# Graph attention and multi-head attention on 64 graphs: first-layer attention terms from Wh rows instead of from the input, and a new order of steps

## The edit

S and its set-up (W a, on VectorE) go. When ScalarE has made the head of a WH tile, VectorE multiplies the tile, still in PSUM, by each of the two halves of a and sums along the row: two instructions a tile, four a graph. The first residual is added in place in x1, the transposed output has two buffers, and the pipeline is one pass shorter, with a new order of steps on every engine. Of the reordering the diff below shows TensorE, ScalarE and VectorE; removed lines of the two latter are left out.

```diff
 
-PJ_ORDER = (("PV0", 5), ("PV1", 5), ("ZT", 2), ("WH0", 2), ("V0", 4), ("WH1", 2), ("V1", 4), ("Q0", 3), ("K0", 3),
-            ("AT0", 2), ("WO0", 5), ("WO1", 5), ("AT1", 2), ("Q1", 3), ("K1", 3), ("OB", 3), ("S", 1))
-PASSES_BEHIND = 6
+PJ_ORDER = (("K0", 3), ("WO0", 5), ("WO1", 5), ("AT0", 2), ("AT1", 2), ("Q1", 3), ("WH0", 1), ("WH1", 1), ("K1", 3),
+            ("OB", 3), ("PV0", 4), ("ZT", 1), ("PV1", 4), ("V0", 3), ("V1", 3), ("Q0", 2))
+PASSES_BEHIND = 5
 
 
...
         w_lo = {m: sb(f"w_lo_{m}", [P, KC, D], F16) for m in names}
-        wa = sb("wa", [P, KC, 2], F32)
-        wa_parts = sb("wa_parts", [P, KC, 2, 2], F16)
-        wa_hi, wa_lo = wa_parts[:, :, 0, :], wa_parts[:, :, 1, :]
+        a_rows = sb("a_rows", [P, 2, D], F32)
...
         o_parts = sb("o_parts", [P, 2, RT * D], F16)
-        ot = sb("ot", [P, 2, RT, KC, P], F16)
+        ot = [sb(f"ot{i}", [P, 2, RT, KC, P], F16) for i in range(2)]
...
                 need_product(sp, "WH1", g - 2)
-                need_product(sp, "S", g - 2)
                 sp.dma_start_transpose(h0t[g % 2][:].rearrange("p t r c q -> p (t r c) q"),
                                        h_parts[0][:].rearrange("p t n -> p (t n)")).then_inc(h0t_landed[g % 2], 16)
...
-                need(pool, y_done, 2 * (g - 2))
-                pool.tensor_tensor(x1[g % 3][:, r, :], mixed[:, r, :], x_in[g % 2][:, r, :], ALU.add).then_inc(x1_done, 1)
+                pool.tensor_tensor(x1[g % 3][:, r, :], x1[g % 3][:, r, :], x_in[g % 2][:, r, :], ALU.add).then_inc(x1_done, 1)
 
...
                     need_evicted(pool, f"PV{r}", g)
-                need(pool, ot_landed, 16 * g)
+                if g:
+                    pool.wait_ge(ot_landed[(g - 1) % 2], 16 * ((g - 1) // 2 + 1))
...
 
-            def attention_terms(g):
-                pe.wait_ge(h0t_landed[g % 2], 16 * (g // 2 + 1))
-                if g == 0:
-                    pe.wait_ge(wa_lo_done, 1)
-                dst, t = take_pj("S", g), h0t[g % 2]
-                for r in range(RT):
-                    both, heads = dst[:, 4 * r:4 * r + 4], dst[:, 4 * r:4 * r + 2]
-                    pe.matmul(both, t[:, 0, r, 0, :], wa_parts[:, 0, :, :], start=True, stop=False)
-                    for c in range(KC):
-                        pe.matmul(heads, t[:, 1, r, c, :], wa_hi[:, c, :], start=False, stop=False)
-                    for c in range(1, KC):
-                        last = pe.matmul(both, t[:, 0, r, c, :], wa_parts[:, c, :, :], start=False, stop=(c == KC - 1))
-                last.then_inc(pj_ready, 1)
-
             def spread_terms(g):
 
-                need_evicted(pe, "S", g)
+                pe.wait_ge(s_done, 4 * (g + 1))
                 if g == 0:
                     pe.wait_ge(ident_ready, 1)
                 dst = take_pj("ZT", g)
...
 
             def project_o(g, r):
-                pe.wait_ge(ot_landed, 16 * (g + 1))
-                rows_times_weight(f"WO{r}", g, r, ot, "o")
+                pe.wait_ge(ot_landed[g % 2], 16 * (g // 2 + 1))
+                rows_times_weight(f"WO{r}", g, r, ot[g % 2], "o")
...
                 if live(i - 5):
                     project_o(i - 5, 1)
                 if live(i - 2):
+                    mix_rows(i - 2, 0)
                     mix_rows(i - 2, 1)
                 if live(i - 3):
                     project_qk(i - 3, "q", 1)
+                if live(i - 1):
+                    project_wh(i - 1, 0)
+                    project_wh(i - 1, 1)
+                if live(i - 3):
                     project_qk(i - 3, "k", 1)
                 if i == 3:
                     sum_out_bias()
-                if live(i - 1):
-                    attention_terms(i - 1)
+                if live(i - 4):
+                    probs_times_v(i - 4, 0)
+                if live(i - 1):
+                    spread_terms(i - 1)
+                if live(i - 4):
+                    probs_times_v(i - 4, 1)
+                if live(i - 3):
+                    scores(i - 3, 1)
+                    project_v(i - 3, 0)
+                    project_v(i - 3, 1)
+                if live(i - 2):
+                    project_qk(i - 2, "q", 0)
...
                 mixed_rows = product(f"AT{r}", g)
-                need(act, x1_done, 2 * (g - 1) + r + 1)
-                act.activation(mixed[:, r, :], mixed_rows, ACT.Prelu, scale=1 / WS ** 2,
+                need(act, y_done, 2 * (g - 2))
+                act.activation(x1[g % 3][:, r, :], mixed_rows, ACT.Prelu, scale=1 / WS ** 2,
                                alpha=LEAK).then_inc(pj_free[bank(f"AT{r}", g)], 1)
...
+                if live(i - 4):
+                    exps(i - 4, 3, 1)
+                if live(i - 3):
+                    qk_head(i - 3, "q", 0)
+                if live(i - 4):
                     p_head(i - 4, 2)
                 if live(i - 1):
                     normalise(0, i - 1, 0)
+                if live(i - 3):
+                    qk_head(i - 3, "k", 0)
                 if live(i - 1):
                     normalise(0, i - 1, 1)
                 if i == 1:
                     weight_head("gat")
                     weight_head("q")
                 if i == 2:
                     weight_head("k")
                     weight_head("v")
                     weight_head("o")
                 if live(i - 4):
+                    p_head(i - 4, 3)
+                if live(i - 3):
+                    exps(i - 3, 0, 0)
+                    exps(i - 3, 0, 1)
                 if live(i - 2):
+                    mix_leaky(i - 2, 0)
+                    mix_leaky(i - 2, 1)
+                if live(i - 3):
+                    p_head(i - 3, 0)
+                    exps(i - 3, 1, 0)
+                    exps(i - 3, 1, 1)
+                    qk_head(i - 3, "q", 1)
+                if live(i - 1):
+                    wh_head(i - 1, 0)
+                if live(i - 3):
+                    p_head(i - 3, 1)
+                if live(i - 2):
+                    normalise(1, i - 2, 0)
+                    normalise(1, i - 2, 1)
+                if i == 2:
+                    bv_head()
+                if live(i - 1):
+                    wh_head(i - 1, 1)
+                if live(i - 3):
+                    qk_head(i - 3, "k", 1)
+                if live(i - 1):
+                    z_leaky(i - 1)
+                    z_exp(i - 1)
+                    p0_scaled(i - 1)
+                if live(i - 3):
+                    exps(i - 3, 2, 0)
+                    v_head(i - 3, 0)
+                    exps(i - 3, 2, 1)
+                    exps(i - 3, 3, 0)
+                    v_head(i - 3, 1)
...
-            def s_sums(g):
-                need_product(dve, "S", g)
-                need_product(dve, "ZT", g - 1)
-                need(dve, z_leaky_done, g)
-                dve.tensor_reduce(s_terms[:], pj[:, bank("S", g), 0:4 * RT].rearrange("p (r part s) -> p r s part", part=2, s=2),
-                                  AX_X, ALU.add).then_inc(pj_free[bank("S", g)], 1)
+            def row_dots(g, r):
+
+                dve.wait_ge(wh_hi_done, 2 * g + r + 1)
+                if g == 0:
+                    dve.wait_ge(a_loaded, 16)
+                if r == 0:
+                    need(dve, z_leaky_done, g)
+                    need(dve, z_exp_done, g)
+                for s in range(2):
+                    need(dve, s_done, 4 * g + 2 * r + s - 1)
+                    dve.scalar_tensor_tensor(out=dot_terms[:, s, :], in0=pj[:, bank(f"WH{r}", g), :], scalar=1.0,
+                                             in1=a_rows[:, s, :], op0=ALU.mult, op1=ALU.mult,
+                                             accum_out=s_terms[:, r, s:s + 1]).then_inc(s_done, 1)
...
 
-            def attention_vectors():
-                dve.wait_ge(w_loaded["gat"], 16)
-                dve.wait_ge(a_loaded, 16)
-                for c in range(KC):
-                    for s in range(2):
-                        if c:
-                            dve.wait_ge(wa_summed, 2 * (c - 1) + s + 1)
-                        dve.scalar_tensor_tensor(out=wa_prod[:, s, :], in0=w_raw["gat"][:, c, :], scalar=WS, in1=a_rows[:, s, :],
-                                                 op0=ALU.mult, op1=ALU.mult, accum_out=wa[:, c, s:s + 1]).then_inc(wa_summed, 1)
-
-            def wa_remainder():
-                dve.wait_ge(wa_hi_done, 1)
-                dve.tensor_tensor(wa_lo, wa[:], wa_hi, ALU.subtract).then_inc(wa_lo_done, 1)
-
             def scale_biases():
...
+                if live(i - 2):
+                    stats_of(1, i - 2, 0)
+                    stats_of(1, i - 2, 1)
+                    norm_terms(1, i - 2)
+                if i == 2:
                     scale_biases()
                     weight_remainder("k")
                     weight_remainder("v")
                     weight_remainder("o")
                     bv_remainder()
+                if live(i - 1):
+                    row_dots(i - 1, 0)
```

(238 more changed lines are left out.)

## The program it belongs to

```python
h = relu(layernorm(x))                       # layer 0: one head, additive terms
Wh = h @ W                                   # 512 x 512
s_i, s_j = Wh @ a[:512, 0], Wh @ a[512:, 0]  # one number for each row, twice
e = leaky(s_i[:, :, None] + s_j[:, None, :])
attention = softmax(where(adj > 0, e, -9e15), axis=1)
x = x + leaky(attention @ Wh)

h = relu(layernorm(x))                       # layer 1: 8 heads of 64
q, k, v = h @ Wq + bq, h @ Wk + bk, h @ Wv + bv
attn = softmax(where(adj > 0, q k^T / 8, -1e9))
x = x + relu(concat(attn @ v) @ Wo + bo)
```

## Baseline

| | before |
|---|---|
| median of 3 runs | 2329.18 us |
| the profiled execution's own time | 2329.82 us |
| span of the profiled execution | 2328.0 us |
| mean granted TensorE clock | 0.993 |
| TensorE (PE) busy | 2260.9 us, 97% |
| VectorE (DVE) busy | 1290.7 us, 55% |
| ScalarE (ACT) busy | 1568.6 us, 67% |
| GpSimd (POOL) busy | 1646.5 us, 71% |

### One profiled run, no edit

The page is one execution under the profiler, slowest core; times in us unless marked ns, Lnnn a source line. Parts: engine busy times, 40 slices in busy tenths (PEclk is TensorE's granted clock), DMA queues, the critical chain, the costliest instruction groups (busy, mean ns, idle before and its releaser), DMA issues.

```text
span 2328.0 us, 60540 instructions
## 1 busy us (share of the span) xinstructions
PE 2260.9 (97%) x21900; PEld 1481.6 (64%) x21900; DVE 1290.7 (55%) x5147; ACT 1568.6 (67%) x4040; POOL 1646.5 (71%) x1225
## 2 busy tenths in 40 slices
PE   2999999999999999999999999999999999999996
PEld 1666666666666666666666666666666666666664
DVE  4555655555556556556556456456556555555553
ACT  3767667667667677676676676676676676676662
POOL 4677777676776776776776776776777777777762
PEclk8999999999999999999999999999999999999998
DMA  5576786776667677677677767767767767767654
GB/s 167 113 152 137 153 152 137 150 151 144 146 148 149 140 155 145 139 153 148 141 151 153 141 147 152 146 145 150 149 137 154 153 136 154 154 136 149 147 112 107
DMA packets 1023688, 337.14 MB, mean 145 GB/s; under 512 B 971424, under 2 KB 987808, under 8 KB 1023392
## 3 DMA queue, kind: packets, MB, share of 16 engines
q1 hardware_dynamic: 1023392, 333.27, 69.0%
HBM read 56.37 MB, written 33.55 MB: 39 GB/s over the span
## 4 chain that ended last, share of the span: by engine, by line
PE 93%; POOL 2%; issue 1%; DVE 1%; DMA 1%; ACT 1%; SPq 0%; POOLq 0%; DVEq 0%; ACTq 0%
PE pj L427 28%; PE pj L428 28%; PE pj L429 28%; PE lg L513 8%; PE pj L468 1%; DMA x_in<-in_x_dram 1%; DMA ot<-o_parts 1%; PE pj L456 1%; POOL p_parts L365 1%; PE pj L458 0%; POOL o_parts L376 0%; POOL x L360 0%; DVE y_out L874 0%; POOL o_parts L372 0%; DVE stats L765 0%
## 5 line engine op out<-in xcount | busy, mean ns | idle before, releaser
L660 ACT ACTIVATE p_exp<-scores_neg,negmax 128x256 f32<-128x256 f32 x1024 | 507.8, 498 | 268.4 <-DVE negmax L829 265.1
L365 POOL TENSOR_TENSOR p_parts<-p_exp,p_parts 128x1024 f16<-128x1024 f32 x256 | 546.5, 2135 | 21.7 <-ACT p_parts L669 21.6
L360 POOL TENSOR_TENSOR x<-mixed,x_in 128x512 f32<-128x512 f32 x128 | 160.1, 1272 | 360.1 <-DVE y_out L858 347.5
L829 DVE CUSTOM_DVE_ANT_0 scores_neg<-lg,mask 128x256 f32<-128x256 f32 x1024 | 387.2, 420 | 0.4 <-issue 0.3
L756 DVE TENSOR_TENSOR wh_lo<-pj,wh_hi 128x512 f16<-128x512 f32 x128 | 87.8, 686 | 388.8 <-ACT wh_hi L602 388.8
L345 POOL TENSOR_TENSOR h_parts<-hn,h_parts 128x1024 f16<-128x1024 f32 x128 | 272.8, 2131 | 10.3
L427 PE MATMUL pj<-h1t,w_hi_q 128*128 128x256 f16 x1024 | 279.2, 273 | 0.9 <-DMA h1t<-h_parts 0.8
L429 PE MATMUL pj<-h1t,w_lo_q 128*128 128x256 f16 x1024 | 279.1, 273 | 0.0
L428 PE MATMUL pj<-h1t,w_hi_q 128*128 128x256 f16 x1024 | 279.1, 273 | 0.0
L427 PE MATMUL pj<-h1t,w_hi_k 128*128 128x256 f16 x1024 | 279.1, 273 | 0.0
L429 PE MATMUL pj<-h1t,w_lo_k 128*128 128x256 f16 x1024 | 279.1, 273 | 0.0
(11 more groups left out here) (115 smaller groups left out, 6283.3 us busy)
## 6 DMA issues: line engine op xcount, KB each, us to landing
x_in<-in_x_dram SPq DMA_DIRECT2D x64, 512.0 KB, 4.2
out_dram<-y_out SPq DMA_DIRECT2D x64, 512.0 KB, 5.1
adj_in<-in_adj_dram SPq DMA_DIRECT2D x64, 256.0 KB, 3.3
pt<-p_parts SPq DMA_TRANSPOSE x256, 3.9
p_exp<-in_L_gnn_W_dram SPq DMA_DIRECT2D x1, 1024.0 KB, 7.5
scores_neg<-in_L_gnn_Wq_dram SPq DMA_DIRECT2D x1, 1024.0 KB, 10.4
maskt<-mask SPq DMA_TRANSPOSE x64, 2.5
h0t<-h_parts SPq DMA_TRANSPOSE x64, 4.4
```

The costliest lines, as they stand in the source:

```text
L360: pool.tensor_tensor(x1[g % 3][:, r, :], mixed[:, r, :], x_in[g % 2][:, r, :], ALU.add).then_inc(x1_done, 1)
L365: pool.tensor_tensor(p_parts[k % 2][:, 1, :], p_exp[:, k % 2, :, :].rearrange("p j n -> p (j n)"), p_parts[k % 2][:, 0, :], ALU.subtract). ...
L660: last = act.activation(p_exp[:, k % 2, s, :], scores_neg[:, k % 2, s, :], ACT.Exp, bias=negmax[:, k % 2, s:s + 1], scale=-1.0, accum_out= ...
L829: last = dve.tensor_tensor_reduce(out=scores_neg[:, k % 2, s, :], in0=lg[:, k % 2, j, r * N:(r + 1) * N], in1=mask[g % 4][:, r, :], scale= ...
```

## Expected

TensorE, busy 97% of the span, was taken to set the pace: 2329 - 26 (S) - 4 (fill and drain) + 1 (scattered waits) = 2300 us, with 8 chances in 10 for 2278 to 2342.

## Measured

Run time went up by 1.6%.

The changed kernel takes 2366.26 us, the median of 4 runs (2362.50 to 2369.21), against 2328.98 us before: 1.016 of it, with a 95% interval of 1.0145 to 1.0174. It is slower by 37 us where 29 us less had been forecast.

What follows compares the result with a forecast made beforehand.

Steps and rivals of the forecast that it cites:

- S holds TensorE for 0.41 us a graph, 26 us in all: On TensorE's stream: removing S's matmuls saves 0.41 us a graph, 26 us in 64 graphs.
- VectorE carries the row dots off the path: On VectorE: four row dots a graph cost 177 us in all, bringing it to about 1465 us, 64%, off the path.
- fill and drain together give 4 us: At the run's start and end: WH comes first and the pipeline is a pass shorter, saving 4 us.
- The order seems just to allow it; I add 1 us for scattered waits: Between WH1 and ZT: a head, two dots and their queue just fit beside K1 and PV0; 1 us added.
- The way to the other side: ScalarE or VectorE about 1 us late at second WH tile, TensorE waits before ZT: 64 us more; slower by over 0.2%: 0.21.

## Review

### Why the prediction was wrong

The main cause of the 37 us is the order in which SyncE issues transfers, a part of the reordering that the prediction didn't weigh. The changed kernel issues the load of x, the load of adj and the store of y, 1.25 MB, within about 2 us ahead of the transpose of h1; in the pass shown they had stood 9 us behind the mask's transpose, which waited for GpSimd. That transpose of h1 then lands in 7.8 us instead of 4.3, and TensorE stands before Q0. Issuing it also holds SyncE's queue for 4.9 us instead of 1.9 (medians), so the transpose of o goes out 1.2 us after its parts are ready, and TensorE stands before WO. With only these three transfers moved to other places of the same queue, the changed kernel took 2305.78 us, 60 us less, and 0.9903 of the kernel before.

- That S holds TensorE for 0.41 us a graph, 26 us in all: right. With the transfers moved, two graphs lie 34.70 us apart, against 35.10 before. It was not to be had in the old order alone: there, S cut to 2 of 16 matmuls gave 9.8 us where its matmuls' starts add up to 22.
- That VectorE carries the row dots off the path: right. They took 689 ns each, and with dots of an eighth of the length the kernel took 2367.01 us, no less than with whole ones. VectorE's volume was underestimated, 1540 us instead of 1465, since a residual addition that the forecast left as it was went from 673 to 1270 ns. That did not set the time: with the three transfers moved it took 1374 ns, in the faster kernel.
- That fill and drain together give 4 us: wrong in sign. TensorE's first WH starts 9 us sooner, but the sixth graph's Q0 comes 3.3 us later and the drain is 4.2 us longer. In the fill the 21.1 us of waiting for S's vectors became 16.6 us for the first transposed h, 4.1 us more before later WHs and 4.5 us before the first Q0. In the drain TensorE waits 5.4 us before PV instead of 2.1, and 8.5 us before WO instead of 7.9. With the transfers moved the fill is still 1.2 us longer and the drain 4.5 us; in the other runs of the new order the fill was from 2.6 us shorter to 2.1 us longer. What lengthens them was not tried.
- "The order seems just to allow it; I add 1 us for scattered waits": this is the step that failed. It checked one tight place, ZT behind the second WH tile, and no other. ZT waited twice, 9.8 us in all, and Q0 behind the h1 transpose in most graphs. In place of the 1 us the steady passes lost 58 us that the order of the transfers alone took away (2066.00 - 2007.74, from the sixth graph's first Q0 matmul to the last's). Counted from start to start of the matmuls, 40 of them lie ahead of Q0, in 40 graphs, and 14 ahead of WO, in 20. 3 more are matmuls of Q in two stretches of 3.4 us in which the granted clock was 0.50 (1.2 GHz), each behind a wait of over 2 us.
- The way to the other side was priced at 2364 us, and 2366.26 us came, but by another mechanism: the number is chance, since ZT hardly waited.

Why so few microseconds of landing cost so much can be worked out. By the traces (medians over the steady passes), the transpose is issued 13.0 us after AT1's last start, 11.5 before: ScalarE ends h1's normalising 0.7 us later, and GpSimd, which made a remainder of the probabilities p ahead of h1's parts before too, now makes the mask there as well, 1.93 us. Q0 is due 20.4 us after AT1's last start, so a landing has 7.4 us. With 5.1 to 6.0 us it is nearly always in time; at 7.1 some graphs are late, and at 7.8 most are. The kernel before left 9.3 us (issued at 11.5, Q0 at 20.8) for a landing of 4.3. The change so spent 1.9 us of this slack ahead of any transfer, 1.5 by making h1's parts later and 0.4 by taking S out of the stream, and 3.5 by the later landing, 2.7 of them by the bunch of transfers (7.8 against 5.1 us). That the bunch decides is shown; the orders of ScalarE and GpSimd were read from the traces and not tried alone, and the 0.8 us from 4.3 to 5.1 stay open.

The Trainium skill, in "DMA: Bandwidth & Descriptors", section "Queues, rings and completion order", says that each DMA engine takes the descriptors of one ring in order. The traces fit this: all these transfers are issued on SyncE's one queue, and the transpose's landing grows with the transfers issued in front of it, from 5.1 to 7.8 us. Why it is those 2.7 us, and not the 3.6 us that the load of x alone took with the three moved apart, no run here shows.

### What to carry to other kernels

When a change reorders a software pipeline, go through every queue, that of the transfers as well, and ask of each transfer that the bounding engine waits for: what is issued right ahead of it, and by how much does it land before it is needed? Put bulk loads and stores where nothing urgent follows, and beware of an entry that waits long for an engine: all behind it goes out as one bunch. Look also at what stands behind that transfer in the same queue: here the o transpose went out late because the h1 transpose was slow to issue. Busy shares don't show this: 167 us of row dots on VectorE cost nothing, and three transfers in the wrong place cost 60 us.

### What was not expected of the hardware

A transpose of the same size landed in a median of 5.1 to 7.8 us, by what was issued in the 2 us before. The price is not even: from 5.1 to 6.0 us of landing the kernel lost 4 us, from 6.0 to 7.1 it lost 21, and from 7.1 to 7.8 another 35. Not all of it is Q0's: from 6.0 to 7.1 us TensorE's waits grew by 8.2 us for the transposed h1 and by 8.3 us for the transposed o. SyncE itself shows it, as the issue of one h1 transpose held its queue for 4.9 us in the median, 6.3 us at most, against 1.9 before.

The last residual addition on VectorE, one instruction with the same operands in both kernels, took 673 ns on average before and 1270 ns after (691 to 2616 ns). The long ones ran while GpSimd made remainders of h and p; that this is the reason was not tried.
